# Transposed rows kept for a shared MLP, its weights loaded ahead, its sums added by transfers, in a fused attention and experts kernel

## The diff under test

In attention, each group's routing steps take a new order, given by `plan`: in a group that does not open a batch the logits go from step 4 to 5, the choice of experts from 8 to 7, the slots from 11 to 10, the sums and entries from 14 and 15 to 12 and 13. The norm of the next group's queries and keys is made in three parts (4, 2 and 2 tiles) in place of two halves, the layer norm of the next batch in two halves in place of one piece, and its statistics are spread over four steps. Some waits of TensorE that another wait already covers are left out. Each transposed and split row tile of the routing is also stored to memory (`xT_rows`), 512 KB per group.

In the second stage the six earlier blocks are loaded already transposed and split, and their 24 tiles are no longer transposed and split there. The MLP's and the router's weights and the first such block are loaded during the last attention group; the layer-norm statistics of the last batch are taken while attention's last rows are added. Gate and up results are copied out of PSUM by ScalarE (the copies of the up part are new), as are the down results. The results of blocks 0 to 3 are added to the sums in memory by accumulating transfers that GpSimd issues; blocks 4 and 5 are loaded, added on VectorE and stored; blocks 6 and 7 are added to the rows in SBUF. The order of the work on TensorE, VectorE and ScalarE is new. The expert stage is as before.

The diff, cut to its core; of the second stage mostly the new lines are shown, without the old ones that they replace.

```diff
+        xT_rows = dram("xT_rows", ((BATCH - 1) * TILES, P, 2, CHUNKS, P))
         scratch = dict(nc=nc, retire=retire, xn_rows=xn_rows, sum_rows=sum_rows, slot_table=slot_table, gu_split=gu_split, dn_split=dn_split,
-                       rt_split=rt_split,
+                       rt_split=rt_split, xT_rows=xT_rows, stats3=sb(outer, "stats3", [P, TILES, 6]),
...
     with ExitStack() as shared:
+        gu, dn, rt_last, xs0 = kept = shared_weights(sb, shared)
+    with ExitStack() as shared:
...
+    PARTS = [(0, 4), (4, 6), (6, 8)]
+    NP = len(PARTS)
...
     def x_turn_at(kind, n):
-        return {3: [0], 4: [1, 2], 5: [3, 4], 6: [5, 6], 7: [7]}.get(n, []) if kind.over else []
+        return {4: [0, 1], 5: [2, 3], 6: [4, 5], 7: [6, 7]}.get(n, []) if kind.over else []
+
+    def x_stats_at(kind, n):
+        return [2 * n, 2 * n + 1] if kind.over and n < 4 else []
...
-        return {10: 0, 13: 1}.get(n) if kind.over else {9: 0, 13: 1}.get(n)
-
...
-    RT_TURN, RT_LOGIT, RT_CHOOSE, RT_SLOT, RT_ROWS, RT_PRODS, RT_SUMS, RT_ENTRY = 3, 4, 8, 11, 11, 12, 14, 15
...
+    Plan = namedtuple("Plan", "front normed turn logit choose slot prods sums entry")
+
+    def plan(kind):
+
+        return Plan(3, 5, 6, 8, 9, 12, 13, 14, 15) if kind.fresh else Plan(0, 2, 3, 5, 7, 10, 11, 12, 13)
...
+            if kind.last:
+                sp.wait_ge(S["projected"], (G + 1) * TILES)
+                sp.dma_start(gu[:].bitcast(F32), m["gu_split"]).then_inc(sem("l_gu_in"), 16)
+                sp.dma_start(xs0[:].bitcast(F32), m["xT_rows"][0:QUAD].rearrange("t p a c n -> p t a c n")).then_inc(sem("l_xs_in0"), 16)
+                sp.dma_start(rt_last[:].bitcast(F32), m["rt_split"]).then_inc(sem("l_rt_in"), 16)
+                sp.dma_start(dn[:].bitcast(F32), m["dn_split"]).then_inc(sem("l_dn_in"), 16)
+            if kind.route:
+                hold(sp, S["r_low"], G - GROUPS + 1)
+                sp.dma_start(m["xT_rows"][bass.ds(G - GROUPS, 1)].squeeze(0), xrT[:].bitcast(F32)).then_inc(S["xT_out"], 16)
...
+                hold(sp, S["xT_out"], 16 * (G - GROUPS + 1))
...
+            hold(dve, S["xT_out"], 16 * (R + 1))
...
+            if t:
+                dve.wait_ge(S["rows_added"], TILES * G + t)
+                nc.vector.bn_stats(m["stats3"][:, t - 1, :], acc[:, t - 1, :]).then_inc(sem("l_stats"), 1)
...
-            pe.wait_ge(S["xnT_low"], TILES * B + 4 * q + 4)
+            if not (free and free[0] is S["xnT_low"] and turned >= 4 * q + 3):
+                pe.wait_ge(S["xnT_low"], TILES * B + 4 * q + 4)
...
+        def add_down(j):
+
+            pool.wait_ge(S["down_copied"], QUAD * (j + 1))
+            nc.gpsimd.dma_start(rows_of(m["sum_rows"], j), downs[j % 2][:], accum_op=ALU.add).then_inc(added[j % 2], 16)
...
+        add_down(0)
         products(0)
+        add_down(1)
         pool.wait_ge(S["entries_made"], 3)
         for i in range(EARLY // 3):
-            scatter_choice(m, i, sem("table_part"))
+            table(i)
+        add_down(2)
         products(1)
+        add_down(3)
...
+        def take_down(j, t):
+            act.wait_ge(S["down_made"], QUAD * j + t + 1)
+            if t == 0 and 2 <= j < ADDED + 2:
+                act.wait_ge(added[j % 2], 16 * (j // 2))
+            elif t == 0 and j >= ADDED + 2:
+                act.wait_ge(S["base_made"], j - 2 - ADDED + 1)
+            nc.scalar.activation(downs[j % 2][:, t], bank[2 + t % 2], ACT.Copy).then_inc(S["down_copied"], 1)
...
+        def take_gated(j):
+
             act.wait_ge(S["gated"], 3 * j + 3)
+            if j >= 2:
+                act.wait_ge(S["inner_low"], 2 * (j - 2) + 2)
+            k = j % 2
+            nc.scalar.activation(gate[k][:, 0], psX[0][:], ACT.Silu).then_inc(S["set_copied"], 1)
+            nc.scalar.activation(gate[k][0:TAIL, 1], bank[0][0:TAIL], ACT.Silu).then_inc(S["set_copied"], 1)
+            nc.scalar.activation(up[k][:, 0], psX[1][:], ACT.Copy).then_inc(S["set_copied"], 1)
+            nc.scalar.activation(up[k][0:TAIL, 1], bank[0][64:64 + TAIL], ACT.Copy).then_inc(S["set_copied"], 1)
...
+        def base(j):
+            dve.wait_ge(S["down_copied"], QUAD * (j + 1))
+            if own(j) is None:
+                dve.wait_ge(base_in, 16 * (j - ADDED + 1))
+            nc.vector.tensor_tensor(rest(j)[:], downs[j % 2][:], rest(j)[:], ALU.add).then_inc(S["base_made"], 1)
...
+        means(0)
         normed(0)
         low_rows(0)
+        inner(0)
+        means(1)
+        inner_low(0)
         normed(1)
+        inner(1)
         low_rows(1)
+        inner_low(1)
         choose(0)
+        inner(2)
+        slot_rows(0)
+        inner_low(2)
+        onehots(0)
         choose(1)
+        inner(3)
+        inner_low(3)
+        entries(0)
         slot_rows(1)
         onehots(1)
+        inner(4)
+        inner_low(4)
         entries(1)
+        inner(5)
+        inner_low(5)
+        inner(6)
+        inner_low(6)
+        base(4)
+        inner(7)
+        inner_low(7)
+        base(5)
+        base(6)
+        base(7)
...
+        def gated(j):
+            if own(j) is None:
                 pe.wait_ge(xs_in[j % 2], 16 * (j // 2 + 1))
+            else:
+                pe.wait_ge(S["low"], QUAD * (own(j) + 1))
+            for part, (dst, at) in enumerate(((psX[0][:], slice(0, P)), (psX[1][:], slice(P, 2 * P)), (bank[0], slice(2 * P, GU)))):
                 if j:
+                    pe.wait_ge(S["set_copied"], 4 * (j - 1) + (1, 3, 4)[part])
                 if own(j) is None:
+                    dst = dst.rearrange("p (t n) -> p t n", n=P)
+                for c in range(CHUNKS):
+                    moving = parts(xnT[own(j)], c) if own(j) is not None else (xs[j % 2][:, :, 0, c], xs[j % 2][:, :, 1, c])
+                    last = mm3(dst, parts(gu, c, at), moving, c == 0, c == CHUNKS - 1)
+                last.then_inc(S["gated"], 1)
...
+        gated(0)
+        for i in range(QUAD):
+            turn(i)
+        gated(1)
         pe.wait_ge(S["rt_in"], 16)
         logits(0)
         pe.wait_ge(S["dn_in"], 16)
         for t in range(QUAD):
+            down(0, t)
+            turn(QUAD + t)
+        gated(2)
+        logits(1)
+        slots(0)
+        for j in range(1, LAST):
+            for t in range(QUAD):
+                down(j, t)
+            if j + 2 < LAST:
+                gated(j + 2)
+            if j == 2:
+                slots(1)
```

More of the change, by code:

```diff
@@ L614, in _, with newton_qk @@
     def _(pool):
[L615 to L621, removed]
+        def newton_qk(G, i):
+            at = slice(*PARTS[i])
+            v, t, minus_half, y = (x.rearrange("p t s -> p (t s)") for x in (newt[:, 0, at], newt[:, 1, at], newt[:, 2, at], rn[:, at]))
+            c = [newton[:, k:k + 1].to_broadcast([P, (at.stop - at.start) * 2 * PAIR]) for k in range(2)]
+            pool.wait_ge(S["seeded"], NP * G + i + 1)
+            newton_steps(v, minus_half, t, y, c, S["newton_chain"], (NP * G + i) * 12, S["rn_made"])
         def newton_steps(v, minus_half, t, y, c, chain, n, made):
@@ L634, in newton_steps, with newton_x @@
                 nc.gpsimd.tensor_tensor(y, y, t, ALU.mult).then_inc(chain if i + 1 < NEWTON else made, 1)
[L636 to L640, removed]
+        def newton_x(B, q):
+            at = slice(4 * q, 4 * q + 4)
+            c = [newton[:, i:i + 1].to_broadcast([P, 4]) for i in range(2)]
+            pool.wait_ge(S["ln_seeded"], 2 * B + q + 1)
+            newton_steps(newt1[:, 0, at], newt1[:, 2, at], newt1[:, 1, at], rstd[:, at], c, S["ln_chain"], (2 * B + q) * 12,
+                         S["ln_rstd"])
         def newton_row(R):
@@ L646, in newton_row, with norm_qk @@
             newton_steps(newt2[:, 0], newt2[:, 2], newt2[:, 1], rstd2[:], c, S["r_newton"], R * 12, S["r_rstd"])
[L648 to L652, removed]
+        def norm_qk(G, i):
+            newton_qk(G, i)
+            pool.wait_ge(S["rope_done"], 2 * (NP * G + i) + 2)
+            pool.wait_ge(S["rn_made"], NP * G + i + 1)
+            for t in range(*PARTS[i]):
                 r = rn[:, t, :].unsqueeze(2).to_broadcast([P, 2 * PAIR, DK])
@@ L681, in body @@
                     low_values(G, n // 2 - 2) if n >= 4 else low_values(G - 1, 2 * PAIRS - 2 + n // 2)
-                if kind.over and n == 2:
-                    newton_x(b + 1)
-                if kind.route and n == front(kind) + 1:
+                if kind.over and n in (2, 4):
+                    newton_x(b + 1, n // 2 - 1)
+                if kind.route and n == plan(kind).front + 1:
                     newton_row(R)
@@ L690, in body @@
                         scatter(j)
-                if kind.route and n == RT_PRODS:
+                if kind.route and n == plan(kind).prods:
                     products(R)
@@ L694, in body @@
                     norm_qk(G + 1, rms_at(kind, n))
-        newton_x(0)
-        norm_qk(0, 0)
-        norm_qk(0, 1)
+        for q in range(2):
+            newton_x(0, q)
+        for i in range(NP):
```

(108 more changed lines are left out.)

337 lines of the change are left out of this document (119 added, 218 removed).

## The computation

```python
x = x + attn(layernorm(x))              # 16 heads, causal, with rotary and RMS norms
h = layernorm(x).reshape(4096, 512)
scores = sigmoid(h @ router.T)          # 64 experts in 8 groups
...                                     # best 4 groups, best 8 experts, weights scaled by 2.5
moe = sum over the 8 experts of weight * ((silu(h_e @ w_gate) * (h_e @ w_up)) @ w_down)
shared = (silu(h @ sh_gate) * (h @ sh_up)) @ sh_down      # inner width 176
x = x + moe + shared
```

## Where the time went without the edit

| | |
|---|---|
| Median of 3 executions | 3652.3 us (3647.91 to 3669.46) |
| The profiled execution's own time | 3646.28 us |
| Its span in the trace | 3644.6 us |
| TensorE (PE) busy over the span | 3148.6 us (86%) |
| VectorE (DVE) busy | 2461.8 us (68%) |
| ScalarE (ACT) busy | 1721.7 us (47%) |
| GpSimd (POOL) busy | 1498.9 us (41%) |
| Attention in full swing, 300 to 2700 us | PE busy 2182.50 of 2400 us, granted clock 0.99 |
| The stretch of the second stage, 2700 to 3010 us | granted clock 0.66 to 0.79 |
| Experts, 3010 to 3644 us | PE busy 577.10 of 634 us, granted clock 0.94 |

### Its profile

How to read it: one execution, slowest core, us unless ns; L and a number is a source line. 1 busy time by engine, 2 the same in 40 slices (tenths; PEclk the granted TensorE clock), 3 DMA queues, 4 the chain that set the end, 5 groups by cost and what they waited for, 6 DMA issues and landing times. The chain is left out here.

```text
span 3644.6 us, 69790 instructions
## 1 busy us (share of the span) xinstructions
PE 3148.6 (86%) x20960; PEld 2715.1 (74%) x20960; DVE 2461.8 (68%) x5686; ACT 1721.7 (47%) x4049; POOL 1498.9 (41%) x2449
## 2 busy tenths in 40 slices
PE   3499999898989988998898899989876685999997
PEld 1388888787878878888787788888765454888876
DVE  2366766767777787777777677777766224777775
ACT  2255655555555544555555455555531112555554
POOL 0132332234444343335444343444421604777775
PEclk7699999999999999999999999999996676999999
DMA  8401100120100011101011120101012115999997
GB/s 276 160 31 38 40 26 26 61 82 33 47 32 35 32 55 63 65 32 44 34 35 55 35 77 32 46 32 46 17 59 93 57 70 153 237 246 239 247 239 159
DMA packets 184983, 308.74 MB, mean 85 GB/s; under 512 B 27040, under 2 KB 104736, under 8 KB 175504
## 3 DMA queue, kind: packets, MB, share of 16 engines
q1 hardware_dynamic: 132976, 220.89, 17.7%
q0 software_dynamic: 37120, 67.33, 9.8%
q10 hardware_dynamic: 14752, 18.88, 1.5%
HBM read 227.28 MB, written 79.83 MB: 84 GB/s over the span
## 5 line engine op out<-in xcount | busy, mean ns | idle before, releaser
L660 POOL TENSOR_TENSOR attnT<-scaled,attnT 128x256 fp32r<-128x256 f32 x256 | 186.9, 736 | 918.4 <-ACT attnT L746 917.8
L932 DVE TENSOR_TENSOR pT<-bank,pT 128x512 fp32r<-128x512 f32 (+3 forms) x768 | 400.6, 549 | 88.2 <-ACT pT L759 87.6
L759 ACT ACTIVATE pT<-bank 128x512 fp32r<-128x512 f32 (+3 forms) x768 | 353.5, 501 | 148.6 <-PE bank L1235 145.5
L733 ACT ACTIVATE probs<-psS,nmax 128x128 f32<-128x128 f32 (+7 forms) x512 | 388.4, 759 | 51.6 <-DVE nmax L914 51.6
L914 DVE TENSOR_REDUCE nmax<-psS 128x1 f32<-128x128 f32 (+7 forms) x512 | 383.0, 748 | 5.3 <-PE psS L1220 2.7
L1235 PE MATMUL bank<-ident,probs 128*128 128x128 f32 x2304 | 348.9, 279 | 42.1 <-DVE pT L932 41.5
L98 PE MATMUL bank<-pT,lat 128*128 128x256 f32 (+1 forms) x1280 | 369.7, 289 | 0.0
L99 PE MATMUL bank<-pT,lat 128*128 128x256 f32 (+1 forms) x1280 | 362.2, 283 | 0.0
L100 PE MATMUL bank<-pT,lat 128*128 128x256 f32 (+1 forms) x1280 | 360.4, 282 | 0.0
L714 ACT ACTIVATE sq<-bank 128x512 f32<-128x512 f32 x256 | 153.1, 598 | 407.1 <-PE bank L100 404.8
L98 PE MATMUL bank<-wqk,xnT 128*128 128x256 f32 x1024 | 303.6, 297 | 21.3 <-DVE kT L908 15.6
(11 more groups left out here) (350 smaller groups left out, 9568.8 us busy)
## 6 DMA issues: line engine op xcount, KB each, us to landing
wqk<-wqk_split SPq DMA_DIRECT2D x32, 1280.0 KB, 5.5
wvo<-wvo_split SPq DMA_DIRECT2D x32, 1024.0 KB, 4.8
gu_raw<-in_w_gate SPq DMA_DIRECT2D x64, 352.0 KB, 4.8
gu_raw<-in_w_up SPq DMA_DIRECT2D x64, 352.0 KB, 6.1
dn_raw<-in_w_down SPq DMA_DIRECT2D x64, 256.0 KB, 3.8
wqk_split<-part ACTq DMA_DIRECT2D x10, 1024.0 KB, 7.7
wvo_split<-vo ACTq DMA_DIRECT2D x16, 512.0 KB, 7.7
acc<-in_x SPq DMA_DIRECT2D x16, 512.0 KB, 5.0
```

Source lines behind the costliest of these rows:

```text
L660: nc.gpsimd.tensor_tensor(attnT[:, 1, h, at], scaled[u % 2][:], attnT[:, 0, h, at].bitcast(F32), ALU.subtract).then_inc(S["attn_low"], 1)
L733: nc.scalar.activation(probs[n % 4][:, 0:(t + 1) * P], psS[:, n % 2, 0:(t + 1) * P], ACT.Exp, bias=nmax[:, n % 4:n % 4 + 1], scale=1.0, ac ...
L759: nc.scalar.activation(pT[u % 2][:, 0, 4 * c:4 * c + k, (n % 2) * P:(n % 2 + 1) * P], psT[c][:, 0:k * P].rearrange("p (j q) -> p j q", q=P ...
L932: nc.vector.tensor_tensor(pT[u % 2][:, 1][at], psT[c][:, 0:k * P].rearrange("p (j q) -> p j q", q=P), pT[u % 2][:, 0][at].bitcast(F32), AL ...
```

## A guess before measuring

In the stretch between attention and the experts, TensorE's work and waits were taken to set the end. About 115 us off there and 10 us net off in attention gave 3527 us, range 3465 to 3585 us.

## Timing with the edit

The edit cost 0.8% of the run time.

The changed kernel takes 3677.6 us, the median of 15 executions (3663.32 to 3714.51), against 3651.55 us of the kernel before in as many. The ratio is 1.008, with a 95% interval of 1.0056 to 1.0104: slower by 0.8%. The second stage became faster about as forecast, and attention lost more than that.

The account below looks back on a forecast made before the run.

Parts of the forecast that it names:

- 115 us off in the second stage: Between attention and the experts: transposes and waits before them go, some waits stand, the clock rises; about 115 us off.
- 93.4 us of transposes and the idle time before them: Second stage: 22.3 us of TensorE's transposes of earlier rows and 71.1 us idle before them all go.
- at most 30 us of other waits: Second stage: of 32.0 us idle left and new waits (expert choice, PSUM copies, accumulating transfers), no more than 30 us stand.
- a higher clock gives back 20 us: Second stage: less idle raises the granted clock, giving back about 20 us of the remaining 185 us of TensorE's work.
- 71.1 us of waits before the transposes: Second stage: TensorE's idle time, 33.6 us for the load of rows and 37.5 us for VectorE's split, all goes.
- the net at 10 us off: Attention: two TensorE waits partly go, against more small instructions on VectorE and GpSimd; net 10 us off.
- 50.4 us for a bank ahead of the slots' matmul: Attention: 21 waits of the slots' matmul for a scaled bank should partly go, since the slots move one step.
- 15.8 us for the normed queries and keys: Attention: this wait of TensorE, 15.8 us, should partly go too.
- more small instructions on VectorE and GpSimd: Attention: set against the two waits that should partly go; no size of its own, only the net of 10 us off.
- The way named in which the time could end on the other side: Reordered groups open new bank waits, 4 us in each of 32 groups, taking back 128 us: about 3655 us; little chance.

## Afterwards

### Why the prediction was wrong

The forecast was 3527 us, 115 us off in the second stage and 10 us off in attention; the kernel took 3677.6 us. The main cause is in attention: the third part of the norm of queries and keys made it 67.8 us longer, and a VectorE loop that had come to lie badly in its instruction stream 44.7 us.

**The second stage was right.** The forecast was that 93.4 us of transposes and the idle time before them go, that at most 30 us of other waits stand, and that a higher clock gives back 20 us. Measured from attention's last addition to the load of the finished table, the stage fell from 339.2 to 235.3 us, 103.9 us, with the granted clock up from 0.67 to 0.74. TensorE's busy time fell by 39.1 us; without the 22.3 us of transposes that leaves 16.8 us for the clock. Its idle time fell by 65 us, from 131 to 66, where 71.1 us of waits before the transposes and a little more were forecast to go. The forecast looked at a stretch that ended 41 us before that load; up to there TensorE was idle for 35 us after, against the 30 us forecast. In the last 41 us it was idle for 28 us before and 31 us after.

**The step that failed is "the net at 10 us off" in attention.** It set two waits of TensorE, 50.4 us for a bank ahead of the slots' matmul and 15.8 us for the normed queries and keys, as gains against "more small instructions on VectorE and GpSimd", and gave these no price. Attention became 123.7 us longer, and the runs split that:

- *The third part of the norm of queries and keys, 67.8 us: the main cause.* With the norm back in two halves the kernel took 3564.3 us, against 3630.0 us with three parts. Both had some tiny memsets ahead of VectorE's loops, which keep these from being fetched anew (71 and 77 instruction packets in all, against 126 in the changed kernel). TensorE waited twice in most inner routed groups for VectorE's split of the probabilities, 2.6 and 2.4 us in the group looked at, and its granted clock fell to 0.50 behind these waits. With one piece of the norm moved by one step, and all instructions kept, the kernel took 3589.9 us and attention was 40.1 us shorter, so a good part of the price is where the part stands. What holds VectorE there is known in part only. One of the part's seed instructions, 0.17 us when nothing is in the way, was recorded at up to 3.10 us beside GpSimd's two products of 1.31 us; but groups in which it took 0.25 us were as long, as VectorE then waited 2.2 us for the second product to make its sums. The unrouted groups took 71 to 73 us with the third part and without it, and only 8.4 us of the 67.8 us lie ahead of the routed groups, so it looks harmless where VectorE has room.
- *Where VectorE's loop lies in its instruction stream, 44.7 us.* The loop became longer, and in two of the three routed batches its instructions were fetched anew in every pass: five packets of 8192 bytes a group, and a gap of 2.56 us on VectorE at the loop's turn. With 80 memsets put once at the start, and no loop touched, the kernel went from 3677.6 to 3630.0 us; with 23 memsets, which move the last batch's loop into the same state, its groups went from 81.9 to 85.3 us and the kernel to 3709.6 us. Nothing in the prediction looked at code size.
- *The new order of the routing steps: no gain.* The forecast took the slots' wait of 50.4 us to go in part, and it fell to about 14 us; but the projection behind it then waited 37.0 us for the slots' bank. The new order also has VectorE's sums wait for GpSimd's second product, 49.4 us in all with two halves, where the old order had no such wait. With two halves the old order took 3555.3 us and the new 3564.3 us, which the noise doesn't tell apart. The other wait, 15.8 us for the normed queries and keys, did go, to 1.5 us in the changed kernel; with two halves and the new order it was 27.0 us, so the third part took it away, and cost more elsewhere.

These effects are read from where attention ended, in one profiled execution of each kernel. 67.8 and 44.7 us are 112.5 of the 123.7 us, and the old order, set on top of the two halves, took off another 11.6 us, which brings attention back to its length before. The sum depends on the way taken: with three parts the old order made attention 7.3 us longer, so under the old order the third part is worth 86.7 us. The clock carries about half of what was lost: over the routed groups the same 11480 matmuls had TensorE busy for 1614.8 us before and 1671.4 us after, in a stretch 112 us longer, with the granted clock down from 0.99 to 0.93. The Trainium skill, "TensorE: Matmul & The Clock Gate", section "HAM oscillation — how this bites in real kernels", tells of kernels whose clock falls after gaps in TensorE's work. The trace agrees that it does: behind waits of 2.6 and 2.4 us matmuls started every 0.21 us, and every 0.12 us later.

**The way named in which the time could end on the other side** was new waits of about 4 us for banks in each of 32 groups, 128 us in all, and about 3655 us. The size was near the 123.7 us by luck: the losses came in the 24 routed groups, and as waits for VectorE, as the stall of its loop and as a lower clock, not as waits for banks of 4 us each. In a routed group of 78 us TensorE was busy for 71.0 us and VectorE for 59.4, so there was little room for such waits, and a chance of 0.03 for slower was far too low.

The 8 us more in the expert stage, whose code is the same, are left open: over the runs here that stage took between 593.9 and 612.9 us, with no pattern that these runs explain.

### What to carry to other kernels

A change of several parts is forecast part by part, and the part that adds only small instructions is priced where it lands: look in the trace at what the engine that takes them, and GpSimd beside it, have to do at that moment. A long record of a small instruction is a hint and not yet the cause; look for copies of the same group in which it is short, and see whether they are shorter too. Here they were not. When a loop of an engine grows, compare the intervals of copies of the same loop in the program: if they differ while the work is the same, look for instruction packets in them, and shift the stream before a schedule is blamed. Here the changed kernel with the norm in two halves and 45 memsets took 3564 us, 2.2% below the kernel before, where the change as it was made gave 0.8% above.

### What the runs showed of the hardware

- VectorE's loop over the inner routed groups took 85.3 us a group in one place of its instruction stream and 81.9 us in another. The slow place had five packets of 8192 bytes per pass and a 2.56 us gap at the turn; 80 instructions ahead of the loops switched this off for two batches, and 23 switched it on for the last. The Trainium skill, "Runtime: NRT & Kernel Launch", section "Instruction fetch mechanics", says that a taken branch to a target outside the window that is held forces a fetch before the engine goes on, and names blocks of 16 KiB. The stall agrees. The packets of this queue are 8192 bytes, five to a pass; no run here shows the size of a block.
- A VectorE seed of 128x8 took 0.17 us alone and 3.07 us beside two GpSimd products of 1.31 us each; 44 of them took 26.9 us in the kernel with 80 memsets, and 46 took 7.9 us with the part one step later. The profile records the held time as busy time of VectorE.
- TensorE's waits of 2.6 and 2.4 us, 2.7 us apart, were followed by matmuls at a granted clock of 0.61 and 0.50 up to 1732.4 us, and a wait of 2.0 us by 3.2 us at 0.50.
